# Attention with V kept token-major, softmax on diagonal squares, and products in alternating array halves

## The edit

The 16 chunks of Q and K stay. V is projected in four units of 128 tokens x 512 features, so that tokens stand on partitions; VectorE adds its bias, ScalarE and GpSimd split it, and it is written to a DRAM tensor and read back with (token, head) on partitions, in pieces of 256 bytes. Two quads that use the two halves of the features make a pair, four pairs a block. VectorE takes from the scores only the 32x32 squares on the diagonal (two tokens), and the softmax works on these 128x256 values: GpSimd adds the negated maximum and divides, ScalarE takes one exponential, VectorE adds up and transposes within 32x32 squares. The squares are put into a zeroed 128x128 matrix per group for the weighted product. The matmuls of scores alternate between the upper and the lower 64 rows of the array, those of the weighted values between the left and right 64 columns. There are three banks for projections in place of two. The attention output is stored per pair, in another layout, and the routing phase reads it accordingly.

```diff
-SLOT = [0, 2, 5, 8, 10, 13, 16, 18]
-ALONE = [0, 2, 4, 6, 8, 10, 12, 14]
+PAIR = [0, 5, 10, 16]
+PAIR_ALONE = [0, 1, 3, 4]
+SUMMED, TURNED, SPLIT, WEIGHED = 1, 2, 3, 5
...
+        stage_w = late
+        values = late[:, 0:2].rearrange("p a d -> p (a d)").bitcast(F16).rearrange(
+            "p (f j x) -> p f j x", f=2, j=P // TOK)
+        probs_t = late[:, 2:4].rearrange("p a d -> p (a d)").bitcast(F16).rearrange(
+            "p (s w j t) -> p s w j t", s=2, w=2, j=GROUPS)
...
+        score_ps = ps("score_ps", [P, GROUPS, P])
+        attn_ps = ps("attn_ps", [P, QUAD, P])
...
+                def store_v(b, u):
+
+                    sp.wait_ge(v_lo_made, b.times(4, u + 1))
                     sp.sem_inc(apart, 1)
-                    par = b.base % 2
-                    sp.dma_start(attn_dram[bass.ds(b.times(P), P), :],
-                                 attn[:, par].rearrange("p a k t -> p (a k t)")).then_inc(attn_stored[par], 16)
+                    t, c = u // 2, u % 2
+                    sp.wait_ge(values_landed[t], b.times(16))
+                    sp.sem_inc(apart, 1)
+                    sp.dma_start(v_dram[t * P:(t + 1) * P, c * D:(c + 1) * D],
+                                 vt[:, u % 2].rearrange("p h w d -> p (h w d)")
+                                 ).then_inc(v_stored[u], 16)
+
+                def load_values(a, half):
+
+                    for u in range(2 * half, 2 * half + 2):
+                        sp.wait_ge(v_stored[u], a.times(16, 16))
+                        sp.sem_inc(apart, 1)
+                    sp.wait_ge(attn_made, a.times(2 * NP))
+                    sp.sem_inc(apart, 1)
+                    sp.dma_start(values[:, half], v_dram.rearrange("(f j t) (h x) -> f (t h) j x", f=2, t=TOK, h=H)[half]
+                                 ).then_inc(values_landed[half], 16)
+
+                def store(a, i):
+
+                    sp.wait_ge(attn_kept, a.times(NP, i + 1))
+                    sp.sem_inc(apart, 1)
+                    sp.dma_start(attn_dram[bass.ds(a.times(NP * P, i * P), P), :],
+                                 attn[:, i % 2].rearrange("p f o t -> p (f o t)")).then_inc(attn_stored[i % 2], 16)
...
                 def step(b, proj, attend, more):
+                    if more and attend:
+                        load_x(b.plus(1))
+                    if attend:
+                        for half in range(2):
+                            load_values(b.plus(-1), half)
                     if more:
-                        if attend:
-                            load_x(b.plus(1))
                         load_ctx(b.plus(1))
                     elif proj:
                         load_wo()
-                    if attend:
-                        store(b.plus(-1))
+                    for n in range(CHUNKS):
+                        if proj and n >= QKC and ends(n):
+                            store_v(b, unit(n) - QKC)
+                        if attend:
+                            for i in due(n, WEIGHED, proj):
+                                store(b.plus(-1), i)
...
+                def split_v(b, u):
+                    pool.wait_ge(even_kept, b.times(UNITS, QKC + u + 1))
                     pool.sem_inc(apart, 1)
-                    pool.tensor_tensor(probs[:, q % 2], probs[:, q % 2],
-                                       rsums[:, q % 2, :].unsqueeze(2).broadcast_to([P, QUAD, P]),
+                    pool.tensor_tensor(v_part(u, 1), v_whole(u), v_part(u, 0), ALU.subtract).then_inc(v_lo_made, 1)
...
+                def lower(a, i):
+
+                    pool.wait_ge(max_made, a.times(NP, i + 1))
+                    pool.sem_inc(apart, 1)
+                    pool.tensor_tensor(sc[:, i % 2], sc[:, i % 2],
+                                       neg_max[:, i % 2, :].unsqueeze(2).broadcast_to([P, GROUPS, SQ]), ALU.add
+                                       ).then_inc(lowered, 1)
+
+                def divide(a, i):
+
+                    pool.wait_ge(rsum_made, a.times(NP, i + 1))
+                    pool.sem_inc(apart, 1)
+                    pool.tensor_tensor(sc[:, i % 2], sc[:, i % 2],
+                                       rsums[:, i % 2, :].unsqueeze(2).broadcast_to([P, GROUPS, SQ]),
                                        ALU.mult).then_inc(probs_made, 1)
...
+                def keep_v(b, u):
+
+                    act.wait_ge(odd_kept, b.times(UNITS, QKC + u + 1))
+
+                    act.wait_ge(v_stored[(u - 2) % 4], b.times(16, 16 * (u >= 2)))
+                    act.activation(v_part(u, 0), v_whole(u), ACT.Copy).then_inc(even_kept, 1)
...
+                def exps(a, i):
+                    act.wait_ge(lowered, a.times(NP, i + 1))
+                    act.activation(sc[:, i % 2], sc[:, i % 2], ACT.Exp).then_inc(exp_made, 1)
+
+                def split_probs(a, i):
+                    act.wait_ge(probs_turned, a.times(NP, i + 1))
+
+                    act.wait_ge(attn_made, a.times(2 * NP, 2 * (i - 1)))
+                    for k in range(P // SQ):
+                        act.activation(square(probs_t, k)[:, i % 2, 0, :, k * SQ:(k + 1) * SQ],
+                                       square(sc_t, k)[:, i % 2], ACT.Copy).then_inc(probs_hi_made, 1)
...
+                def keep_v(b, u):
+                    dve.wait_ge(projected, b.times(UNITS, QKC + u + 1))
+
+                    dve.wait_ge(v_lo_made, b.times(4, u - 1))
+                    dve.scalar_tensor_tensor(whole_v[:, u % 2], proj_ps[(QKC + u) % BANKS][:], 1.0 / SCALE,
+                                             bias_v[:, (u % 2) * 512:(u % 2 + 1) * 512], ALU.mult, ALU.add
+                                             ).then_inc(odd_kept, 1)
...
+                def maxima(a, i):
+                    dve.wait_ge(scored, a.times(2 * NP, 2 * (i + 1)))
+
+                    dve.wait_ge(probs_turned, a.times(NP, i - 1))
+                    for k in range(P // SQ):
+                        last = dve.tensor_tensor(square(sc, k)[:, i % 2], square(score_ps, k)[:, :, k * SQ:(k + 1) * SQ],
+                                                 square(mask, k).unsqueeze(1).broadcast_to([SQ, GROUPS, SQ]), ALU.add)
+                    last.then_inc(extracted, 1)
+                    dve.wait_ge(extracted, a.times(NP, i + 1))
+
+                    dve.wait_ge(lowered, a.times(NP, i - 1))
+                    dve.tensor_reduce(neg_max[:, i % 2, :], sc[:, i % 2], AX_X, ALU.max, negate=True
                                       ).then_inc(max_made, 1)
...
+                def inverses(a, i):
+                    dve.wait_ge(exp_made, a.times(NP, i + 1))
+                    dve.reduce_sum(sums[:, i % 2, :], sc[:, i % 2], AX_X).then_inc(sum_made, 1)
+                    dve.wait_ge(sum_made, a.times(NP, i + 1))
+
+                    dve.wait_ge(probs_made, a.times(NP, i - 1))
+                    dve.reciprocal(rsums[:, i % 2, :], sums[:, i % 2, :]).then_inc(rsum_made, 1)
+
+                def turn_probs(a, i):
+                    dve.wait_ge(probs_made, a.times(NP, i + 1))
+
+                    dve.wait_ge(probs_lo_made, a.times(NP, i - 1))
+                    dve.transpose(sc_t[:, i % 2].rearrange("p j t -> p (j t)"),
+                                  sc[:, i % 2].rearrange("p j t -> p (j t)")).then_inc(probs_turned, 1)
+
+                def split_probs(a, i):
+                    for k in range(P // SQ):
+                        dve.wait_ge(probs_hi_made, a.times(NP * P // SQ, i * (P // SQ) + k + 1))
+                        hi, lo = (square(probs_t, k)[:, i % 2, w, :, k * SQ:(k + 1) * SQ] for w in range(2))
+                        last = dve.tensor_tensor(lo, square(sc_t, k)[:, i % 2], hi, ALU.subtract)
+                    last.then_inc(probs_lo_made, 1)
+
+                def keep_attn(a, i):
+                    dve.wait_ge(attn_made, a.times(2 * NP, 2 * (i + 1)))
+
+                    dve.wait_ge(attn_stored[i % 2], a.times(16 * NP // 2, 16 * (i // 2)))
+                    for half in range(2):
+                        rows = slice(half * HD, (half + 1) * HD)
+                        got = attn_ps[rows].rearrange("d g (t o r) -> d r o (g t)", o=KC, r=2)
+                        for r in range(2):
+                            last = dve.tensor_copy(attn[r * HD:(r + 1) * HD, i % 2, half], got[:, r])
...
-                def scores(a, q):
-                    if q == 0:
+                def project_v(b, n):
+                    j = unit(n)
+                    t, c = (j - QKC) // 2, (j - QKC) % 2
+                    if n == QKC and b.register is None and b.base == 0:
+                        pe.wait_ge(w_lo_made, CHUNKS)
+                    if not ends(n):
+                        pe.wait_ge(even_kept, freed(b, j))
+                        pe.wait_ge(odd_kept, freed(b, j))
+                    for k in range(KC // 2 * ends(n), KC // 2 * (1 + ends(n))):
+                        ch, cl = (part[:, k, t * P:(t + 1) * P] for part in (ct_hi, ct_lo))
```

(168 more changed lines are left out.)

180 lines of the change are left out of this document (68 added, 112 removed).

## What the kernel has to compute

```python
# 4096 tokens of width D = 1024; H = 16 heads of HD = 64. Per token, head attends to head:
def _L0_xattn_ref(q, k, v, Wq, bq, Wk, bk, Wv, bv, Wo, bo):
    Q = (q @ Wq.T + bq).reshape(bs, sl, H, HD)
    K = (k @ Wk.T + bk).reshape(bs, sl, H, HD)
    V = (v @ Wv.T + bv).reshape(bs, sl, H, HD)
    score = jnp.einsum('bshd,bsgd->bshg', Q, K)      # 16 x 16 for each token
    weight = jax.nn.softmax(score, axis=-1)
    attn = jnp.einsum('bshg,bsgd->bshd', weight, V).reshape(bs, sl, nf)
    return attn @ Wo.T + bo

x = x + jnp.tanh(g_xattn[0]) * _L0_xattn_ref(_layernorm(x), ctx, ctx, ...)
x = x + jnp.tanh(g_ffn[0]) * _L0_ffn_ref(_layernorm(x), ...)   # 64 routed experts, top 6, and a shared one
```

## Baseline

| what | value |
|---|---|
| median of the runs | 3425.87 us |
| the profiled execution, its time / its span | 3419.47 us / 3417.3 us |
| attention / routing / experts, roughly | 0 to 1450 / 1450 to 2100 / 2100 to 3417 us |
| TensorE busy | 3258.9 us (95%) |
| VectorE busy | 2305.6 us (67%) |
| ScalarE busy | 1610.8 us (47%) |
| GpSimd busy | 1335.0 us (39%) |
| mean granted TensorE clock | 0.978 |
| DMA, bytes moved | 496.25 MB, mean 145 GB/s |
| VectorE keeping an odd half of Q or K (L496), mean of one | 356 ns |
| VectorE mask added to a quad of scores (L523), mean of one | 687 ns |
| VectorE copying weighted values out (L554), mean of one | 417 ns |

### Profiler output for the unedited kernel

The page is one execution under the profiler, slowest core; times in us unless marked ns, Lnnn a source line. Parts: engine busy times, 40 slices in busy tenths (PEclk is TensorE's granted clock), DMA queues, the critical chain, the costliest instruction groups (busy, mean ns, idle before and its releaser), DMA issues. The chain is left out here.

```text
span 3417.3 us, 69728 instructions
## 1 busy us (share of the span) xinstructions
PE 3258.9 (95%) x24064; PEld 2167.4 (63%) x24064; DVE 2305.6 (67%) x3881; ACT 1610.8 (47%) x3324; POOL 1335.0 (39%) x1251
## 2 busy tenths in 40 slices
PE   6999999999999999869999998799999999999996
PEld 5888888888888888634444444455555555555553
DVE  7666666666666666657777776566666666666663
ACT  5555555555555555531111111455555555555552
POOL 1111111111111111024554545466666666666663
PEclk9999999999999999979999999899999999999998
DMA  5011111111111111144445443699999999999997
GB/s 198 26 38 39 39 39 39 39 38 39 38 39 38 39 39 39 38 160 133 140 128 144 132 140 95 206 260 287 266 280 268 283 263 285 269 286 276 286 275 142
DMA packets 272432, 496.25 MB, mean 145 GB/s; under 512 B 95975, under 2 KB 177895, under 8 KB 270160
## 3 DMA queue, kind: packets, MB, share of 16 engines
q0 software_dynamic: 79872, 235.06, 29.4%
q1 hardware_dynamic: 192336, 258.25, 23.0%
HBM read 322.97 MB, written 187.11 MB: 149 GB/s over the span
## 5 line engine op out<-in xcount | busy, mean ns | idle before, releaser
L635 PE MATMUL proj_ps<-ct_hi,wk_wv_hi 128*128 128x256 f16 x2048 | 560.8, 274 | 3.6 <-DVE wk_wv_lo L508 3.5
L637 PE MATMUL proj_ps<-ct_hi,wk_wv_lo 128*128 128x256 f16 x2048 | 559.0, 273 | 0.0
L636 PE MATMUL proj_ps<-ct_lo,wk_wv_hi 128*128 128x256 f16 x2048 | 559.0, 273 | 0.0
L1460 POOL DMA_INDIRECT out<-outs,target x256 | 402.3, 1572 | 298.9 <-ACT outs L1537 239.6
L1558 DVE TENSOR_TENSOR ext_lo<-eturn_ps,ext_hi 128x1024 f16<-128x1024 f32 x254 | 311.2, 1225 | 259.8 <-ACT ext_hi L1507 256.6
L332 POOL TENSOR_TENSOR probs<-probs,rsums 128x512 f32<-128x512 f32 x128 | 133.3, 1041 | 756.9 <-DVE rsums L534 756.9
L1431 POOL DMA_INDIRECT rows<-rows_dram,index x256 | 351.4, 1373 | 121.3 <-issue 85.1
L1507 ACT ACTIVATE ext_hi<-eturn_ps 128x1024 f16<-128x1024 f32 x254 | 260.1, 1024 | 213.1 <-PE eturn_ps L1621 213.0
L407 ACT ACTIVATE probs<-probs,neg_max 128x128 f32<-128x128 f32 x512 | 199.1, 390 | 258.0 <-DVE neg_max L527 258.0
L635 PE MATMUL proj_ps<-xt_hi,wq_wo_hi 128*128 128x256 f16 x1024 | 285.1, 278 | 21.4 <-DVE whole L496 7.3
L1621 PE MATMUL eturn_ps<-ident,rows 128*128 128x128 f32 x2032 | 267.4, 275 | 27.2 <-DMA rows<-rows_dram,index 23.8
(11 more groups left out here) (180 smaller groups left out, 8075.4 us busy)
## 6 DMA issues: line engine op xcount, KB each, us to landing
ew_in<-w_up SPq DMA_DIRECT2D x64, 1024.0 KB, 7.5
ew_in<-w_down SPq DMA_DIRECT2D x64, 512.0 KB, 8.1
x_in<-x SPq DMA_DIRECT2D x16, 1024.0 KB, 6.8
c_in<-ctx_t SPq DMA_DIRECT2D x16, 1024.0 KB, 5.4
attn_dram<-attn SPq DMA_DIRECT2D x16, 1024.0 KB, 4.7
a_in<-attn_dram SPq DMA_DIRECT2D x32, 512.0 KB, 5.2
rx_in<-x SPq DMA_DIRECT2D x32, 512.0 KB, 4.8
rows_dram<-yn SPq DMA_DIRECT2D x32, 512.0 KB, 2.7
```

The source lines that it names most:

```text
L635: pe.matmul(out, wh, hi[:, k, :], start=(k == 0), stop=False)
L636: pe.matmul(out, wh, lo[:, k, :], start=False, stop=False)
L637: last = pe.matmul(out, wl, hi[:, k, :], start=False, stop=(k == KC - 1))
L1460: pool.indirect_dma_start(out=out, out_offset=bass.IndirectOffsetOnAxis(ap=target[:, k:k + 1], axis=0), in_=outs[:, k, :], in_offset=None, ...
```

## Timing with the edit

Change in run time: -7.1%.

The kernel now takes 3182.49 us (median of four runs, 3176.6 to 3184.43); beside it the kernel before took 3424.91 us. The ratio is 0.9291, with a 95% interval of 0.9275 to 0.9307.

The account below looks back on a forecast made before the run. TensorE was taken to set the attention phase's pace: 11 to 12 us less per block, about 180 us over 16 blocks, against 55 to 60 us of new losses. 3426 - 180 + 54 gives about 3300 us, range 3215 to 3375.

Parts of the forecast that it names:

- the small products: Score and weighted products in an attention block, about 10.6 us: alternating array halves save half of the possible 5.3 us.
- the stall for V: Attention block: V's 4096 pieces of 256 B, at 50 ns each, return late from DRAM; 2 us of stall per block.
- The transposes: TensorE in attention: float32 transposes leave, 0.92 us for a group of four, so 7.4 us saved per block.
- fewer switches: TensorE in attention: some sixteen switches between kinds of work fewer per block, at about 0.1 us each.
- VectorE: Attention block: VectorE, at an estimated 54 us of 75, nearly full while Q and K are kept; may cost 1 us.
- The block before: Attention before the change: 848 TensorE instructions per block of 256 tokens, at 885 per 90 us stretch, take about 86 us.
- The ends: End of the attention phase, without projections to hide behind: a loss of about 10 us.

## Afterwards

### Why the prediction missed on the size

The direction was right; the time, 3182 us, lies 33 us below the range of 3215 to 3375 us, and the gain of 242 us is twice the 125 us that were forecast. Three terms made most of the difference, each by 2 to 3 us per block: the small products, counted at half of their possible saving (2.65 + 1.6 us forecast, 6.9 measured); the stall for V, which did not come (2 us forecast, none measured); and the loss at the turn of the loop, which no term held (2.0 us).

**The main cause.** TensorE's stream of instructions sets the time of a block of attention, and the change shortened it by about 14 us of 86.8. Two shares are nearly equal. The float32 transposes are gone, about 7 us per block. And the small products run two at a time, one in each half of the array: 24 score products take 0.88 us where 12 took 0.87 us, and 24 weighted ones 0.89 us where 12 took 0.88 us, which is 14.0 us per block before and 7.1 us after. With three of four transposes left out of the kernel before, its blocks away from the turn of the loop became shorter by 3.2 us, all blocks by 4.6 us on average, and the kernel by 58 us. With the halves computed one after the other, the new kernel became slower by 30 us; with dead transposes put back, by 51 us; with both, by 105 us, at 80.1 us per block in place of 73.0. The full size of the halves' share is read from the timelines and not from a run, since products in that order still overlap in part.

**The transposes.** The prediction took 7.4 us per block for them, eight times the 0.92 us of one group of four and four. Only three of the eight pairs of groups, of probabilities and of V, stand side by side like this; the gaps that all transposes of one block make between the starts of its other matmuls sum to 7.0 us. The term stands, 0.4 us too large.

**The halves: the term that was mis-sized.** The prediction counted half of the possible saving of the small products, since each still loads its own weights, and something for fewer switches: 2.65 + 1.6 us. In the trace the weight loads hide entirely: pairs start every 0.055 us, as single products did. Halved products and halved sites together gave 6.9 us. The Trainium skill, TensorE: Matmul & The Clock Gate, section Part 3: Packing small matmuls, states that small matmuls which are given different tile positions run concurrently in the same array. The trace agrees for both kinds here: 0.88 and 0.89 us for 24.

**The stall for V: did not come.** The prediction held a piece of 256 B for 50 ns, from an average of 65 ns over packets of 1.3 KB on average (258.25 MB in 192336), and expected V 18 to 23 us after its last projection, with TensorE waiting 2 us per block. One engine passed a piece every 17.4 ns. In the block traced, both loads were through by 626 us, 13 us after the last projection of V, and the weighted product that needs them began at 629.3 us, 17 us after it as forecast. TensorE's waits hold none for V. The spare time is only some 3 us, so the plan was not free of risk; the price was wrong.

**VectorE.** Its busy time was forecast well, 54 us per block. The loss was put at 1 us, and is 1.4 us of waiting for the split of the turned probabilities.

**The block before was longer than read.** The prediction worked out 86 us from a count of instructions in 90 us. In the loop every second block took 91.5 us, and the average over twelve blocks was 88.8 us; the stretch that was read held no turn of the loop. After the change the blocks take 72.6 to 73.2 us, so the 4.7 us lost at a turn are gone too. That is about 23 us in the five turns traced. The trace shows what such a turn was made of. At one that cost 5.0 us TensorE stood idle twice, 3.7 us in all, and then ran for 3.4 us at the lower level of its clock (256 columns in 0.21 us in place of 0.11; granted clock 0.71 from 810 to 815 us), which costs about 1.7 us more. With two transfers moved away from the turn in the kernel before, one gap of about 2 us was left, the clock fell in two of five turns, and 20 us were won. With three of four transposes left out, one gap of 1.8 us was left, the clock stayed at 1.00, and a turn cost 1.4 us; so it isn't the transfers alone. Why the engines stand still at the turn, and why the new kernel has next to no loss there with its load of x still at that place, stays open; its third bank for projections may help, since the profile puts the gap that was left without most transposes down to a wait for ScalarE to empty one of two (9.2 us in five turns), but no run tried that.

**The ends.** A loss of 10 us was forecast at the end of the phase. The four blocks outside the twelve measured ones should have brought 63 us and brought 46 us by the spans, so 17 us are lost outside the steady blocks; 11 us of them lie after the first product of the output projection, in the later phases. Their cause was not tried.

The sum as measured: 16 x 15.8 = 252 us from the blocks, less 17 us outside them, gives the 235 us between the spans. The forecast was 180 less 54.

### What to carry to other kernels

Where a filled TensorE is the bound, price a change by the start-to-start times of its instructions, site by site, and count products in disjoint array halves at full overlap if they alternate (24 took 0.88 us here, where 12 took 0.87). Ask for a price of small transfers from a stretch that holds only them, not from a queue's average. Measure a block from one recurring load to the next over several passes of a loop, since a single stretch can miss what is lost at its turn, and look at the granted clock behind each gap there. When work is put back as a test, price the copy itself in the trace, and fill the slack of the bound engine before counting.

### What the runs showed that was not expected

- Products in different halves overlap even when each half's products come in a row: the last three of twelve ran beside the first three of the other half (629.79 to 629.91 us, in pairs).
- Eight float32 transposes of 128x128 in a row took 0.97 us and eight of 64 rows, four in each half, 0.30 us, while groups of four in the kernel before took 0.53 and 0.39 us. Whether the longer run or the use of both halves makes the latter cheaper was not tried.
- Reads from DRAM in pieces of 256 B ran at 234 GB/s for 4 us, with 1 MB of V per block passing in about 4.5 us.
- The turn of a loop cost 4.7 us in the kernel before, 1.7 us of it by a lower clock after two gaps; 1.4 us with fewer transposes, at full clock; and at most 0.6 us after the change.
